# A product of zeros in each period of a selective scan, left out

## The diff under test

The function `hold_pace` and its call are left out. The weights' tile of zeros stays, as it serves three products at the start of the kernel. No other instruction differs.

```diff
@@ -1597,10 +1597,6 @@
                                     start=j in (1, 2 * MS + 1), stop=j in (2 * MS - 2, PAIRS - 1))
                         if h:
                             last.then_inc(summed.sem, 1)
-
-                def hold_pace():
-
-                    nc.tensor.matmul(P_y[0:DH, halves[1]], zeros[:], SW[:, 0:HALF], start=False, stop=False)
 
                 def add_skipped(h):
 
@@ -1667,8 +1663,6 @@
                     spread_c(pair + 3)
                     if j in SKIP_PAIRS:
                         add_skipped(SKIP_PAIRS.index(j))
-                    elif j + 2 != 2 * MS:
-                        hold_pace()
 
                 pe.wait_ge(scanned.sem, 2 * end - 2)
                 pe.wait_ge(bz_out.sem, bz_out.at(t))
```

## The computation

```python
A = -jnp.exp(A_log).reshape(K, D_INNER, D_STATE)          # K 4 directions, 128 channels, 16 states
def step(h, inp):
    ut, dt, bt, ct = inp
    dA = jnp.exp(dt[..., None] * A)
    h = dA * h + dt[..., None] * bt[:, :, None, :] * ut[..., None]
    y = jnp.sum(h * ct[:, :, None, :], axis=-1)
    return (h, y)
_, ys = lax.scan(step, h0, (u_t, d_t, B_t, C_t))          # 1024 steps
return jnp.moveaxis(ys, 0, -1) + D[None, :, :, None] * u
```

## Baseline

| | |
|---|---|
| median of 3 runs | 672.75 us (672.07 to 684.27) |
| profiled execution, its time | 673.58 us |
| its span on the slowest core (core 7) | 671.8 us |
| spans of the 8 cores | 667.8 to 671.8 us |
| mean granted clock of the 8 cores | 0.895 to 0.931 |
| core 7: TensorE busy | 545.0 us (81%) |
| core 7: VectorE busy | 528.7 us (79%) |
| core 7: ScalarE busy | 509.4 us (76%) |
| core 7: GpSimd busy | 392.6 us (58%) |
| the products of zeros, L1603 | 48 records, 25.7 us busy, from 56.3 to 434 us |

### Profiler output for the unedited kernel

The page is one execution under the profiler, slowest core; times in us unless marked ns, Lnnn a source line. Parts: engine busy times, 40 slices in busy tenths (PEclk is TensorE's granted clock), DMA queues, the critical chain, the costliest instruction groups (busy, mean ns, idle before and its releaser), DMA issues.

```text
span 671.8 us, 7613 instructions; the slowest of 8 cores (667.8 to 671.8 us)
## 1 busy us (share of the span) xinstructions
PE 545.0 (81%) x2611; PEld 286.7 (43%) x2611; DVE 528.7 (79%) x553; ACT 509.4 (76%) x903; POOL 392.6 (58%) x194
## 2 busy tenths in 40 slices
PE   8877587768869886878767787899699998888986
PEld 3543343435333242434332443335397733433464
DVE  3689998998999576999899899954542655789755
ACT  5799898797994489888989889531366654999952
POOL 2789989889898068998989988924132000000000
PEclk9899887887889999887899788998989799999999
DMA  8755844826632005566483573200000050000000
GB/s 253 251 125 111 191 122 119 192 79 156 145 95 62 1 0 123 116 168 128 108 196 103 137 177 94 64 1 0 0 1 1 19 141 0 1 1 1 1 1 9
DMA packets 16663, 58.65 MB, mean 87 GB/s; under 512 B 3144, under 2 KB 3656, under 8 KB 16368
## 3 DMA queue, kind: packets, MB, share of 16 engines
q1 hardware_dynamic: 16624, 58.15, 35.3%
HBM read 47.49 MB, written 1.21 MB: 72 GB/s over the span
## 4 chain that ended last, share of the span: by engine, by line
PE 25%; ACT 24%; DVE 7%; issue 3%; POOL 2%; DMA 1%; SPq 0%; DVEq 0%; ACTq 0%; POOLq 0%
ACT fourth L798 8%; PE P_y L1450 3%; PE P_m L1566 2%; PE P_b L1566 2%; PE P_y L1806 2%; ACT P_b L821 2%; ACT delta L1010 2%; ACT soft L1010 2%; ACT P_m L821 2%; ACT spare L1010 2%; ACT fourth L1010 1%; PE P_b L1833 1%; PE P_m L1797 1%; DVE state L1132 1%; PE P_c L1833 1%
## 5 line engine op out<-in xcount | busy, mean ns | idle before, releaser
L798 ACT ACTIVATE fourth<-padded,b_turned 128x128 f32<-128x128 f32 x480 | 147.7, 389 | 16.5 <-PE P_b L1566 16.4
L599 POOL TENSOR_TENSOR prod<-prod,spare 128x1024 f32<-128x1024 f32 x42 | 98.3, 2360 | 9.1 <-DVE prod L1132 9.0
L1566 PE MATMUL P_m<-shared_weights,fourth 128*128 128x128 f32 x256 | 45.9, 337 | 64.1 <-ACT fourth L798 64.0
L1450 PE MATMUL P_y<-state,shared_weights 128*64 128x512 f32 x288 | 78.9, 669 | 12.2 <-DVE state L1141 6.7
L1132 DVE TENSOR_TENSOR_SCAN prod<-spare,P_m 128x1024 f32<-128x1024 f32 x32 | 73.0, 2283 | 14.5 <-ACT spare L821 14.0
L1132 DVE TENSOR_TENSOR_SCAN state<-P_m,fourth 128x1024 f32<-128x1024 f32 x32 | 72.9, 2277 | 9.6 <-issue 4.3
L1566 PEld LDWEIGHTS P_m<-shared_weights,fourth 128*128 128x128 f32 x256 | 36.3, 172 | 90.7 <-ACT fourth L798 86.0
L1132 DVE TENSOR_TENSOR_SCAN prod<-spare,P_b 128x1024 f32<-128x1024 f32 x32 | 72.3, 2261 | 0.0
L1450 PE MATMUL P_y<-prod,shared_weights 128*64 128x512 f32 x288 | 69.3, 598 | 0.0
L1132 DVE TENSOR_TENSOR_SCAN state<-P_b,nrm 128x1024 f32<-128x1024 f32 x30 | 68.2, 2273 | 0.0
L1141 DVE TENSOR_TENSOR state<-state,P_c 128x1024 f32<-128x1024 f32 (+1 forms) x60 | 67.8, 1168 | 0.0
(11 more groups left out here) (347 smaller groups left out, 1136.5 us busy)
## 6 DMA issues: line engine op xcount, KB each, us to landing
spare<-bc_store SPq DMA_DIRECT2D x94, 256.0 KB, 4.8
fourth<-bc_store SPq DMA_DIRECT2D x46, 256.0 KB, 4.5
soft<-soft SPq DMA_DIRECT2D x18, 256.0 KB, 5.5
shared_weights<-in_shared_w SPq DMA_DIRECT2D x1, 3892.0 KB, 24.8
lqhk<-delta SPq DMA_DIRECT2D x12, 256.0 KB, 6.1
delta<-gate_store SPq DMA_DIRECT2D x4, 512.0 KB, 9.9
delta<-delta SPq DMA_DIRECT2D x6, 256.0 KB, 6.9
delta<-in_pick_w SPq DMA_DIRECT2D x1, 1024.0 KB, 11.2
```

Source lines behind the costliest of these rows:

```text
L599: last = nc.gpsimd.tensor_tensor(place(pair, dh), place(pair, dh), slots[load % 3], ALU.mult)
L798: last = nc.scalar.activation(to, du, ACT.Identity, scale=b_turned[:, kk // 2, n:n + 1])
L1450: return nc.tensor.matmul(out[:, part], lhsT, rhs[:, part], start=start, stop=stop)
L1566: last = nc.tensor.transpose((P_m, P_b)[dh][:, b * 128:b * 128 + 128], turned_drive[:, dh, b * 128:b * 128 + 128], sw("ident"))
```

## Measured

The kernel now needs 0.88% more time.

| | kernel before | without the products |
|---|---|---|
| median | 672.75 us (5 runs) | 679.43 us (5 runs, 674.29 to 679.57) |
| ratio of the times | 1 | 1.0088, 95% interval 1.0067 to 1.0110 |
| profiled execution, its time | 673.58 us | 674.29 us |
| spans of its 8 cores | 667.8 to 671.8 us | 668.8 to 672.5 us |

The account below looks back on a forecast made before the run. The prediction took VectorE to set the pace in the two scans, with TensorE having idle time. It summed 672.8 us before, minus 0 direct gain, plus 4.5 for longer waits, to 677.3 us, range 670.5 to 690.

Parts of the forecast that it names:

- The direct gain of leaving out 25.7 us of TensorE time is nothing: In both scans: dropping 24 products of 1.07 us gains 0, since the next turn idled 2.03 us waiting for ScalarE.
- The gap of some 3.1 us brings the low clock more often: TensorE's gap ahead of a turn: some 3.1 us without the product, bringing more stretches at 1.2 GHz instead of 2.4.
- VectorE's waits of 14 us in the two scans grow by a third, 4.7 us: Waits for ScalarE's decays and TensorE, about 14 us in two scans, rise by about a third: 14 x 1/3 = 4.7 us.
- The third: Share by which more 1.2 GHz stretches should raise VectorE's waits in the two scans: about 1/3 of 14 us.
- this term: The growth of VectorE's waits in both scans: worked out as 4.7 us, entered in the sum as 4.5 us.
- The 7.1 us per scan: VectorE's waits between 55 and 210 us: 5.4 us for ScalarE's decays and 1.7 us for TensorE.
- Most ordinary periods have slack enough to hide a slow stretch: In the scans: most ordinary periods can absorb a stretch at the low clock; no separate size given.
- The waits lie in the shared periods whatever the clock: Rival, scans: waits sit in shared-work periods; dropping 1.07 us in slow stretches starts turns sooner, 670.5 us; no own chance.
- Nearly every period falls to the low clock, 690 us: Opposite rival, scans: nearly all 30 periods get the low clock, losing 0.6 us or more each, 690 us; no own chance.
- a slow TensorE is busier and gets its clock back: In the scans: a slower TensorE is also busier and regains its clock; no separate size given.

## Review

### Why the prediction was right, and where its sizes were off

The main cause of the slowdown is TensorE's clock in the two scans, each of 16 periods. Without the products TensorE stands idle longer ahead of each turn, the low clock of 1.2 GHz is granted for 103 to 112 us per core in the two scans instead of 68 to 72 us, turns and sums in those stretches take nearly twice as long (eight half products 3.68 us, not 1.94 us), and VectorE, which sets the pace, waits for them: behind the first period 17.1 us per core in place of 13.8 us. The number that shows the cause best is the dose: with no product the kernel took 1.0076 to 1.0088 of the time before, with one product left per scan 1.0075, with products of an eighth of the columns 1.0065, with products in one scan only 1.0039, with one 1, and with two in each place 0.9932, although TensorE then had the most to do. Between the three ratios from 1.0065 to 1.0088 the runs do not decide, as their intervals overlap.

The Trainium skill, in "TensorE: Matmul & The Clock Gate", section "What's actually happening", puts it as "the default state is throttled, and activity releases the throttle". The traces here agree: the dose of TensorE work that does nothing else moved the time at the low clock from 103 to 112 us (no products) down to 38 us (two in each place).

- *The direct gain of leaving out 25.7 us of TensorE time is nothing, as the next turn waits for ScalarE anyway.* Right. The gap ahead of the turn grew from 2.03 to 3.03 us and took in nearly all of the 1.07 us; and with 24 further products the kernel did not lose time but gained 4.4 us.
- *The gap of some 3.1 us brings the low clock more often.* Right: 3.03 us, and the low clock for half as long again (108 for 69 us, means of the profiles).
- *VectorE's waits of 14 us in the two scans grow by a third, 4.7 us.* The mechanism was right; that the size came near is in part luck. The third was taken from no measurement, and the sum then used 4.5 us for this term where 4.7 us had been worked out. The 7.1 us per scan left out 1.8 us in which VectorE waited on the same core for ScalarE's decay in `P_m`; with them it is 8.9 us. In the mean of the cores all waits behind the first period were 13.8 us in both scans, and 4.5 us of them, in the eleventh periods, did not change at all. The waits grew by a quarter, 3.3 us, and the scans by 3.0 to 4.1 us. Two things the forecast did not have made up the rest: 0.6 to 1.3 us outside the scans, whose cause is open, and the slowest core. The mean core lost 4.8 us (672.4 for 667.6), and the time is that of the slowest of eight, which lay 3.7 us above the mean core without the products (1.4 to 5.9 us in single executions) and 2.7 us in the kernel before.
- *Most ordinary periods have slack enough to hide a slow stretch.* Right: in the sixth, eighth, twelfth and fourteenth periods VectorE had no wait of 0.25 us with or without the products. Nearly half of the growth, 1.5 of 3.3 us, stands in the fifteenth, where the sums of `state` start late because they wait for the product that GpSimd took over in the fourteenth (L590, 1.33 us of idle TensorE before them); sums of 1.94 us still end in time, those of 3.68 us do not.
- *The waits lie in the shared periods whatever the clock, and the missing 1.07 us lets slow turns start sooner, 670.5 us.* Right about the place, wrong about the clock and the time. GpSimd shares a product in the sixth, tenth and fourteenth periods, and 9.0 of the 13.8 us of waits stand right behind them, in the seventh, eleventh and fifteenth. But those of the seventh and fifteenth grew from 4.6 to 6.9 us without the products, and with two in each place the waits in the fifth, tenth and thirteenth were gone and those in the eleventh fell from 4.5 to 3.0 us. That a product costs time in a slow stretch was seen only for another place: with the product put between the turns and the sums, ahead of results that ScalarE and VectorE wait for, the kernel took 1.0136 of the time.
- *Nearly every period falls to the low clock, 690 us.* Nearly right about the clock, wrong about the loss. Without the products 12 to 13 of the 16 periods of a scan had more than 1 us at the low clock, but some 10 had that before as well, and the waits grew by 3.3 us over the 30 periods behind the first, 0.1 us each and not 0.6 us. The slow stretches came to about 55 of 184 us of a scan. That a slow TensorE is busier and gets its clock back was right: without the products it was busy for all of the 3.40 us up to 422.4 us at a clock of 0.50, and in the 3.40 us behind them the clock was 0.99.

### What to carry to other kernels

Where TensorE waits in each period of a loop, its idle time need not be free: look at the granted clock of the stretches behind the gaps, and at whether the slower products end after the slack of the engine that sets the pace. Work that fills the gap must stand where TensorE has just handed over its last result and waits for the next input; ahead of a result that another engine waits for, the same product cost more than the clock gave back. Try the dose upwards as well: here two products in each place were 0.7% faster than the one that the kernel had, while one product kept in a single place did nothing measurable.

### What the runs showed that was not expected

A single filled gap did not keep the clock: with one product in the last place of each scan, VectorE's wait behind the slow sums stood in 12 of 16 scans, and on core 4 the clock fell to 0.50 at a gap of 2.03 us, where the kernel with all its products kept 1.00 at a gap of 1.72 us in one scan of core 7. That kernel did not always keep it: in the first scan of the same core the low clock came behind a gap of 2.03 us, and the wait stood in 18 of its 48 scans.

A granted clock between the two levels, 0.81, stood over long stretches of the first scan on some cores and did not keep that scan from being short. With two products, core 0, a window of the first scan (columns as above):

```profile
84.00:88.00 4.00, 4.00 (x19) 1.68 (x19) 4.00 (x2) 3.67 (x9) 2.85 (x2) 0.81 0.30 70
```

That core's first scan took 178.7 us, with VectorE idle for 5.2 us, at a mean clock of 0.83. In one execution of the kernel before, the first scan took 180.7 and 181.7 us on cores 0 and 1 at mean clocks of 0.80 and 0.79, with 21.1 and 27.3 us at 0.50, and 183.0 to 184.4 us on the other six at 0.89 to 0.90, with 37.5 to 41.3 us at 0.50. So the mean clock is a poor measure here, and the time at 0.50 a better one. The Trainium skill, in "TensorE: Matmul & The Clock Gate", section "Seeing it yourself", tells of a peak-current limit that takes the whole die to 13/16 of the clock once three of its cores run dense products. The value of 0.81 agrees with it; that it takes the whole die does not, as in the kernel before only cores 0 and 1 of the four of their die had it. What set it off is not shown by these runs.
